# One of two rounding copies per hidden block of a row end: VectorE or ScalarE

**Trace summary.** One profiled execution on the slowest core, in us unless ns is written; L12 is line 12 of the kernel. 1 busy time (PEld: TensorE's weight loads), 2 busy tenths in 40 slices (PEclk: granted clock), 3 DMA queues, 4 the chain that ended last, 5 costly groups with the idle time before them and its releaser, 6 DMA issues.

```text
span 588.5 us, 7982 instructions
## 1 busy us (share of the span) xinstructions
PE 517.6 (88%) x2837; PEld 373.0 (63%) x2860; DVE 427.7 (73%) x796; ACT 219.4 (37%) x367; POOL 136.6 (23%) x132
## 2 busy tenths in 40 slices
PE   0594899999899999989999999999999746799997
PEld 0482576666576666758666666766667744577776
DVE  3758887997975777796477798735886777997752
ACT  0126635323615233261433344233330027666540
POOL 3140012454001224401322420122330101321220
PEclk9886999999999999999999999999999897999999
DMA  8995004000002000010200001030118940013012
GB/s 286 368 411 240 1 0 162 1 1 1 36 19 88 3 0 2 1 37 19 89 0 0 0 0 53 0 125 1 55 53 323 383 152 2 4 51 126 36 55 89
DMA packets 16608, 48.15 MB, mean 82 GB/s; under 512 B 1600, under 2 KB 1856, under 8 KB 15296
## 3 DMA queue, kind: packets, MB, share of 16 engines
q1 hardware_dynamic: 15760, 47.19, 21.3%
q10 hardware_dynamic: 816, 0.54, 0.4%
HBM read 39.33 MB, written 8.39 MB: 81 GB/s over the span
## 4 chain that ended last, share of the span: by engine, by line
PE 58%; DVE 15%; issue 14%; POOL 6%; DMA 4%; ACT 2%; SPq 0%; DVEq 0%; POOLq 0%
PE bank L386 9%; PE bank L388 8%; PE bank L387 8%; PE bank L683 7%; PE bank L688 7%; PE bank L684 7%; DMA route_w<-in_switch_w 4%; POOL rs L1054 4%; PE bank L490 3%; DVE h_lo L1250 2%; DVE h_hi L1249 2%; PE bank L518 2%; POOL rs_wide L1059 1%; PE bank L594 1%; PE bank L536 1%
## 5 line engine op out<-in xcount | busy, mean ns | idle before, releaser
L683 PE MATMUL bank<-xh,win_hi 128*128 128x512 f32 x300 | 133.7, 446 | 0.0
L684 PE MATMUL bank<-xl,win_hi 128*128 128x512 f32 x300 | 118.1, 394 | 0.0
L688 PE MATMUL bank<-xbf,win_lo 128*128 128x512 bf16 x289 | 80.1, 381 | 1.5
L1054 POOL TENSOR_TENSOR rs<-ms,neg_half 128x16 f32<-128x16 f32 x16 | 49.8, 3114 | 130.2 <-ACT ms L897 130.2
L683 PEld LDWEIGHTS bank<-xh,win_hi 128*128 128x128 f32 x300 | 56.4, 188 | 21.0 <-issue 3.2
L684 PEld LDWEIGHTS bank<-xl,win_hi 128*128 128x128 f32 x300 | 56.5, 188 | 11.1
L1041 POOL TENSOR_TENSOR xa<-xa,b_half 128x512 f32<-128x512 f32 x28 | 40.6, 1461 | 64.5 <-DVE z_lo L1268 32.1
L386 PE MATMUL bank<-w_hi,z_hi 128*128 128x512 f32 x128 | 51.6, 403 | 0.0
L388 PE MATMUL bank<-w_hi,z_lo 128*128 128x512 f32 x128 | 50.1, 391 | 0.0
L387 PE MATMUL bank<-w_lo,z_hi 128*128 128x512 f32 x128 | 49.9, 390 | 0.0
L834 ACT ACTIVATE hf<-bank,w_sel 128x512 f32<-128x512 f32 x64 | 41.9, 687 | 20.0 <-DVE h_lo L1250 9.6
(11 more groups left out here) (185 smaller groups left out, 1044.9 us busy)
## 6 DMA issues: line engine op xcount, KB each, us to landing
route_w<-in_switch_w SPq DMA_DIRECT2D x4, 2048.0 KB, 14.0
route_w<-in_switch_w SPq DMA_DIRECT2D x16, 512.0 KB, 16.3
raw<-in_w_in SPq DMA_DIRECT2D x4, 1280.0 KB, 19.1
xa<-in_x SPq DMA_DIRECT2D x4, 1024.0 KB, 6.4
out<-x SPq DMA_DIRECT2D x16, 256.0 KB, 2.0
x_dram<-x1p SPq DMA_DIRECT2D x12, 256.0 KB, 2.0
xa<-x_dram SPq DMA_DIRECT2D x3, 1024.0 KB, 5.6
x_chunk<-in_x SPq DMA_DIRECT2D x2, 1024.0 KB, 23.3
```

Of the source, the lines that this page charges most:

```text
L683: pe.matmul(bank[:], win_hi[:, c, r, k, :], xh[:, k, :], start=(k == 0), stop=False)
L684: pe.matmul(bank[:], win_hi[:, c, r, k, :], xl[:, k, :], start=False, stop=False)
L688: mm = pe.matmul(bank[:], win_lo[:, c, r, k, :], xbf[:, k, :], start=False, stop=(k == KC - 1))
L1054: pool.tensor_tensor(rs[:], ms[:], neg_half[:], ALU.pow).then_inc(s_rs, 1)
```

**Timings so far.**

| | before |
|---|---|
| median of three runs | 590.75 us |
| the profiled execution: its time, its span | 590.24 us, 588.5 us |
| TensorE busy (share of the span) | 517.6 us (88%) |
| VectorE busy | 427.7 us (73%) |
| ScalarE busy | 219.4 us (37%) |
| GpSimd busy | 136.6 us (23%) |
| mean granted TensorE clock, share of full speed | 0.974 |
| blocks split in the row ends | 3 x 4, starting at 153.70, 253.07 and 352.38 us |

**Task.**

```python
h = jnp.einsum('bhsd,bkfd->bkhsf', xh, w1s) + b1s[:, :, None, None, :]
h = jax.nn.gelu(h, approximate=False)
o = jnp.einsum('bkhsf,bkdf->bkhsd', h, w2s) + b2s[:, :, None, None, :]
o = (o * gate[:, :, None, None, None]).sum(axis=1)
o = o.transpose(0, 2, 1, 3).reshape(b, s, d)
out = x + o
return out @ w3.T + b3
```

**Change tried.** In a row end `h_hi` of the second expert (`k` = 1) is now written by ScalarE (`second_hi`), behind the two gelus of its block; VectorE still writes `h_hi` of the first expert and both `h_lo`. ScalarE's copy of block `c` > 0 waits for O(c-1); in its order it comes before the bias step of O(c-1) (for `c` = 0 before `t1_out` of chunk 3). VectorE waits for it before the second subtraction. Row 0's own feed-forward part is split as before; in the late stage only the count that is waited for is shifted.

```diff
--- before.py
+++ after.py
@@ -843,6 +843,16 @@
                     act.wait_ge(s_gelu, H_JOBS * f + TOPK * c + k + 1)
                     act.activation(hi[:, k, :], src[:, k, :], ACT.Copy).then_inc(s_hh, 1)
 
+            def second_hi(f, c):
+
+                src, hi, _ = hid_set(f, c)
+                if c == 0:
+                    act.wait_ge(s_sel[1], f + 1)
+                else:
+                    act.wait_ge(s_ob, job_ffn(f, f"O{c - 1}") + 1)
+                act.wait_ge(s_gelu, H_JOBS * f + TOPK * c + TOPK)
+                act.activation(hi[:, 1, :], src[:, 1, :], ACT.Copy).then_inc(s_hh, 1)
+
             def z_out(f, c):
                 act.wait_ge(s_ob, job_ffn(f, f"O{c}") + 1)
                 use = ffn_set(f)
@@ -856,12 +866,15 @@
                 begun()
                 t1_out(f, 2)
                 gelu(f, 0)
+                second_hi(f, 0)
                 t1_out(f, 3)
                 gelu(f, 1)
+                second_hi(f, 1)
                 for c in range(KC):
                     z_out(f, c)
                     if c < 2:
                         gelu(f, c + 2)
+                        second_hi(f, c + 2)
 
             def t2_out(b):
                 for t in range(NT):
@@ -1246,13 +1259,16 @@
                     ve.wait_ge(s_gelu, H_JOBS * f + TOPK * c + k + 1)
                     if k == 0 and read_job is not None:
                         ve.wait_ge(s_ob, read_job + 1)
-                    own.do(ve.tensor_copy(hi[:, k, :], src[:, k, :]))
+                    if k == 1 and not (isinstance(f, int) and f == 0):
+                        ve.wait_ge(s_hh, KC * (f - 1) + c + 1)
+                    else:
+                        own.do(ve.tensor_copy(hi[:, k, :], src[:, k, :]))
                     ve.tensor_tensor(lo[:, k, :], src[:, k, :], hi[:, k, :], ALU.subtract).then_inc(s_hl, 1)
 
             def hidden_lo(f, c):
                 src, hi, lo = hid_set(f, c)
                 for k in range(TOPK):
-                    ve.wait_ge(s_hh, H_JOBS * (f - B) + TOPK * c + k + 1)
+                    ve.wait_ge(s_hh, H_JOBS * (f - B) + TOPK * c + KC * (B - 1) + k + 1)
                     ve.tensor_tensor(lo[:, k, :], src[:, k, :], hi[:, k, :], ALU.subtract).then_inc(s_hl, 1)
 
             def xt_split(f, c):
@@ -1489,7 +1505,7 @@
                 w3_add(2 * B - 1, t, job_late(2 * B - 1, f"W{t}"), out_bank(f"W{t}"))
 
 
-VE_ROW_STEPS = 60
+VE_ROW_STEPS = 56
 
 
 def kernel(**inputs):
```

**Predicted.** The prediction took VectorE's chain of copies and subtractions to hold TensorE back in the row ends. A2 starting about 1.1 us earlier in each of three row ends gave 3.3 us, hence 587.5 us, range 585.8 to 589.7.

**After the run.** Change in run time: -0.35%.

The kernel after takes 588.75 us, the median of 20 runs (587.94 to 590.86), against 590.82 us before in 20 runs (589.7 to 592.52). The ratio is 0.9965 with a 95% interval of 0.9957 to 0.9972: 2.1 us or 0.35% faster, between 1.7 and 2.5 us by the interval. The forecast gave its largest chance to a gain of over 0.3%; the median lies just past that line, and the interval (0.28 to 0.43%) reaches to both sides of it.

A forecast was written before the change was run, and what follows sets the result against it.

The forecast's parts named there:

- VectorE's second copy was on the path in three of four blocks: In row ends TensorE waits for VectorE; removing a 0.46 us copy with hand-over gives at most 1.4 us per row end.
- ScalarE does the copy for nothing: In each row-end block ScalarE's 2.7 us of work, including a 0.63 us copy, fits the 3.4 us between blocks.
- The way to the slower side: ScalarE's copy delays bias step and gelus; nine row-end blocks lose 0.21 us each, 1.9 us, giving 592.6 us; slower 0.06.
- The last block gives nothing: The fourth block of a row end is split behind A2's twelve matmuls, which keep TensorE fed, so it adds no gain.
- three times 1.1 us: In each of three row ends, following the waits through three blocks, A2 starts about 1.1 us earlier.
- three row ends give 3.3 us: The gains of about 1.1 us per row end add to 3.3 us for the kernel, giving 587.5 us.
- what comes after moves as a whole: After A2 starts, the rest is TensorE's own work and shifts by the full gain of about 1.1 us per row end.

**Why the prediction was right, and where its sum was off.**

*The main cause: VectorE's second copy was on the path in three of four blocks. Right, and shown.* A row end is the stretch in which four blocks of the hidden layer are rounded, split and multiplied. It was forecast that TensorE waits there for VectorE, so that taking one copy of 0.42 us off VectorE in each block brings the next matmuls forward. Leaving these copies out without making them anywhere else shortened the three stretches from first copy to output tile A2 from 9.79, 9.78 and 9.78 us to 8.99, 8.67 and 8.67 us and gave 587.74 us; the change itself gives 9.02, 8.74 and 8.74 us, 2.85 us in all. The changed kernel takes 588.75 us against 590.82 us.

*ScalarE does the copy for nothing. Right but for 0.17 us.* The forecast had 2.7 us of work per block on ScalarE against blocks 3.4 us apart. With the twelve copies added on ScalarE and all of VectorE's kept, the kernel took 590.90 us (ratio 1.0002, 0.9992 to 1.0011), and the row ends stayed at 9.79, 9.77 and 9.77 us. With the copy moved, VectorE waits for it in the first block only, 0.20 us in the first row end; with the copies left out altogether the three row ends together are 0.17 us shorter. The copy itself takes 0.63 us on ScalarE instead of 0.42 us. The Trainium skill, "Trainium Architecture — The Big Picture", section "The five engines, in one table", lists simple arithmetic among what ScalarE is not for, as VectorE is up to about three times faster per element. The trace agrees in direction, by 0.63 to 0.42 us, a factor of 1.5; that the slower engine wins here is a matter of the path and not of the duration.

*The way to the slower side, in which the blocks hang on ScalarE: 592.6 us. It did not happen.* It put 0.21 us on each of nine blocks, 1.9 us; the 0.17 us above are all that the traces show of it. TensorE still waits for VectorE's subtraction in front of the third block's product (0.35 us in the third row end, 0.47 us before) and not for ScalarE's copy.

*The last block gives nothing. Right.* Its splitting is covered by twelve matmuls of another tile. With that block's copy alone on ScalarE the kernel took 590.84 us, ratio 0.9999; with the other three alone 588.38 us, ratio 0.9956.

*The sum, 3.3 us from three times 1.1 us: too large by 1.2 us at the median.* The term that was mis-sized is "three row ends give 3.3 us", of which 2.85 us came; and "what comes after moves as a whole" did not hold to the end of the kernel.

- The row ends gave 0.77, 1.04 and 1.04 us, 0.45 us less than forecast. All three were priced from the third, which fits the second and third (1.1 us forecast). In the first, TensorE's hidden-layer matmul of the second block waits 0.63 us for the gelus, against 0.38 and 0.40 us in the others, and in the kernel before it waited 0.59 us against 0.39 and 0.38 us, so this could have been read beforehand. Why the gelus come later there is not shown. The product that VectorE's next copy needs is then the limit, and the first block gains nothing: the first two copies are 3.33 us apart before and after. With the copies left out on both engines, VectorE stood 0.37 us idle at that place, waiting for TensorE.
- The remaining 0.7 us or so (2.78 us of shortening in the part with the row ends, 2.1 us between the medians) do not show in the part with the changed code. In the profiled executions 0.22 us went ahead of the first row end and 1.16 us in the late stage. The late stage's length goes with TensorE's granted clock over its first 24 us, also in kernels with unshortened row ends: 102.05 us at 0.84 (the kernel before), 103.17 us at 0.71 (only the last block's copy moved), 104.07 us at 0.64 (copies added on ScalarE). With the change it is 103.21 us, also at 0.71. That the profiled pair differs by only 1.4 us thus goes back to the ends of these two executions and not to the row ends. For the medians it is open how the 0.7 us arise, and whether an earlier start of the late stage makes a lower clock there more frequent. The mean clock over the execution is 0.971 over 19 runs of the kernel before and 0.968 over 20 of the kernel after. It was 0.977 or more in 5 of the 39 runs of the kernel before and of two kernels with its row ends, and in none of 28 with shortened ones, too few to tell. Nor does the mean settle the time: at 0.965 the kernel after took from 588.1 to 590.86 us. The interval of the gain, 1.7 to 2.5 us, stops a little short of the 2.78 us.

**What to carry to other kernels.**

Where an engine is busy for a whole stretch and the one behind it shows gaps that it ends, moving one operation to an engine that is idle at that moment pays, even if the operation is slower there: 0.42 us left the path, and 0.63 us went to where almost nobody waited. Price it block by block: the block that is covered by other work gives nothing, and a block whose next input hangs on another engine gives only up to that engine's end. Price each repetition of a stage by its own rows, as the first of a loop may wait for something else than the third; and compare traces part by part, as 2 us of gain are about what the same late stage varies by from one execution to the next.

**What the runs showed of the hardware.**

- The same code at the same place got its clock differently from one execution to the next. After 6.79 us without a matmul ahead of the late stage, TensorE's granted clock was 0.50; in the second 8 us of the late stage it was 1.00 in one execution and 0.84 to 0.96 in five others, in the third 8 us 1.00 in the one, and 0.79 and 0.58 in the others, in which it had risen and fell again. The late stage lasted from 102.05 to 104.07 us, about as much spread as the change was worth. The Trainium skill, "TensorE: Matmul & The Clock Gate", section "What's actually happening", says that the point at which the clock rises varies by 500 ns either way. The traces agree that it varies, but by more: with windows of 0.5 us, the last at 0.50 before the rise ended 7.5 us behind the late stage's first matmul in one execution and 10.5 us in another. On top of that the clock fell a second time in five of the six executions.
- The part ahead of the first row end, also the same code, lasted from 153.03 to 153.92 us in six profiled executions. In the two longest (153.92 and 153.70 us) 64 routing matmuls of one tile took 6.48 and 6.34 us, in the four others 5.09 to 5.38 us; the granted clock from 27.9 to 34.4 us was 0.56 and 0.59 in the two and 0.74 to 0.79 in the four.
- Two gelus of 0.69 us each take 1.26 to 1.30 us when neither has to wait, so they overlap a little. Before the change the second one mostly stood alone in a row end, up to 0.38 us behind a subtraction; after it they run as pairs.
